# Attention head sums turned in 32x32 blocks by VectorE instead of through TensorE, with a new order of the steps

**Profiler page.** The page is one execution under the profiler, slowest core; times in us unless marked ns, Lnnn a source line. Parts: engine busy times, 40 slices in busy tenths (PEclk is TensorE's granted clock), DMA queues, the critical chain, the costliest instruction groups (busy, mean ns, idle before and its releaser), DMA issues.

```text
span 137.7 us, 3271 instructions; the slowest of 8 cores (133.3 to 137.7 us)
## 1 busy us (share of the span) xinstructions
PE 128.2 (93%) x1292; PEld 95.7 (70%) x1292; DVE 97.9 (71%) x189; ACT 80.1 (58%) x117; POOL 43.4 (32%) x74
## 2 busy tenths in 40 slices
PE   6889899977999989998999899999999999999991
PEld 2258688856677646765666667768778779888981
DVE  6645818895399999958889967726795463586863
ACT  6953465760229345189735944799899743515540
POOL 5493022663004511041320661399251300002000
PEclk9999999996899999999999999999999999999999
DMA  3997597940536400069106100000000000100014
GB/s 93 197 171 228 205 276 248 363 135 30 204 121 186 164 0 0 12 208 301 33 5 124 38 0 5 6 4 5 0 0 5 0 0 0 76 2 5 5 71 152
DMA packets 9870, 12.66 MB, mean 92 GB/s; under 512 B 888, under 2 KB 7552, under 8 KB 9728
## 3 DMA queue, kind: packets, MB, share of 16 engines
q1 hardware_dynamic: 9712, 12.46, 30.3%
q10 hardware_dynamic: 144, 0.00, 0.1%
HBM read 4.98 MB, written 1.05 MB: 44 GB/s over the span
## 4 chain that ended last, share of the span: by engine, by line
PE 70%; DVE 16%; DMA 8%; issue 2%; ACT 2%; POOL 1%; SPq 0%; DVEq 0%; ACTq 0%
PE ring L587 18%; PE ring L561 13%; PE ring L479 9%; DVE rmax L867 9%; PE ring L541 8%; PE ring L504 7%; PE ring L614 5%; DMA mod_sb<-mod_w 4%; DMA xin<-x 4%; DVE rmax L859 3%; PE ring L570 3%; PE ring L516 2%; PE ring L579 2%; PE ring L604 1%; ACT PT L696 1%
## 5 line engine op out<-in xcount | busy, mean ns | idle before, releaser
L696 ACT ACTIVATE PT<-ring 128x1024 f32<-128x1024 f32 x40 | 38.7, 1034 | 2.8 <-PE ring L541 2.6
L867 DVE TENSOR_REDUCE rmax<-ring 128x2 f32<-128x768 f32 (+1 forms) x32 | 32.6, 1085 | 4.1 <-PE ring L516 3.9
L1039 POOL TENSOR_SCALAR_AFFINE_SELECT PT<-PT 128x512 f32<-128x512 f32 (+1 forms) x24 | 19.0, 803 | 37.8 <-ACT PT L696 37.8
L504 PE MATMUL ring<-Ks,Qs 64*128 64x256 f32 (+3 forms) x128 | 20.8, 376 | 3.0 <-DVE rmax L859 1.6
L561 PE MATMUL ring<-PT,Va 128*32 128x256 f32 (+1 forms) x384 | 19.4, 346 | 0.1
L541 PE MATMUL ring<-Qs,Ks 64*128 64x256 f32 (+1 forms) x192 | 18.6, 304 | 0.5 <-ACT PT L696 0.2
L1046 POOL TENSOR_TENSOR rs<-nw,powers 128x2 f32<-128x2 f32 (+1 forms) x9 | 6.4, 711 | 34.4 <-DVE nw L796 34.4
L479 PE MATMUL ring<-hT,qk_sb 128*128 128x256 f32 x64 | 17.0, 418 | 0.2 <-ACT hT L662 0.2
L561 PEld LDWEIGHTS ring<-PT,Va 128*32 128x32 f32 x384 | 12.0, 109 | 6.4 <-ACT PT L696 1.0
L541 PEld LDWEIGHTS ring<-Qs,Ks 64*128 64x128 f32 x192 | 13.2, 186 | 4.0 <-issue 1.9
L504 PEld LDWEIGHTS ring<-Ks,Qs 64*128 64x128 f32 x128 | 11.0, 185 | 7.2 <-issue 4.3
(11 more groups left out here) (83 smaller groups left out, 185.1 us busy)
## 6 DMA issues: line engine op xcount, KB each, us to landing
Ks<-post_area SPq DMA_DIRECT2D x12, 256.0 KB, 3.0
Qs<-post_area SPq DMA_DIRECT2D x12, 256.0 KB, 2.7
xin<-x SPq DMA_DIRECT2D x4, 256.0 KB, 5.0
gated_w<-mod_w SPq DMA_DIRECT2D x1, 1024.0 KB, 7.6
late_sb<-late_w SPq DMA_DIRECT2D x4, 256.0 KB, 4.7
out<-post_area SPq DMA_DIRECT2D x3, 256.0 KB, 2.1
mod_sb<-mod_w SPq DMA_DIRECT2D x1, 512.0 KB, 5.9
gate_sb<-gate_rows SPq DMA_DIRECT2D x2, 256.0 KB, 4.5
```

The costliest lines, as they stand in the source:

```text
L504: mm(ring[:, banks[par], at:at + w], Qs[b][rows, n, q * P:(q + 1) * P], Ks[b][rows, n, 0:w], start=(at == 0), stop=False, skip_group_check ...
L696: fn(PT[:, k % PT_PAIRS, :, :], pair(("score", s, o, v)), ACT.Exp, scale=SCALE).then_inc(taken["act"], 1)
L867: v.tensor_reduce(out=rmax[:, s, qh, n:H:PAIRS], in_=banks[:, :, 0:(qh + 3) * P], axis=AX.X, op=ALU.max)\
L1039: g_.affine_select(out=part, in_=part, compare_op=ALU.is_ge, fill=0.0, base=0, pattern=[[0, 2], [0, heads], [1, P]], channel_multiplier=-1 ...
```

**Timings so far.**

| | before |
|---|---|
| median of 3 runs, us | 139.55 (138.92 to 139.67) |
| profiled execution, us | 139.46 |
| span of its slowest core, us | 137.7 (cores 133.3 to 137.7) |
| PE busy (TensorE matmuls) | 128.2 us, 93% |
| PEld busy (weight loads, overlap PE) | 95.7 us, 70% |
| DVE busy (VectorE) | 97.9 us, 71% |
| ACT busy (ScalarE) | 80.1 us, 58% |
| POOL busy (GpSimd) | 43.4 us, 32% |

**Computes.**

```python
# x (16, 512, 256), 16 heads of 16 features; all float32
mod = (silu(c) @ wmod).reshape(16, 6, 1, 256)      # sa, ca, ga, sb, cb, gb
h = layernorm(x) * (1 + ca) + sa
q, k, v = split(h @ in_proj.T)
attn = softmax(where(causal, q @ k.T / 4, -inf))   # per head
x = x + ga * ((attn @ v) @ out_proj.T)
h = layernorm(x) * (1 + cb) + sb
hp = shift_by_one_token(h)                         # zeros first
r = sigmoid((mu_r * h + (1 - mu_r) * hp) @ W_r.T)
kk = (mu_k * h + (1 - mu_k) * hp) @ W_k.T
x = x + gb * (r * (square(relu(kk)) @ W_v.T))
```

**Change tried.** The head sums leave PSUM by a VectorE transpose in 32x32 blocks (`pv` on VectorE) instead of a ScalarE copy. A new step `heads`, per octet, divides by the sums and turns the result back in 32x32 blocks with VectorE, straight into `aT`. `head_t`, `attn_t`, their TensorE transposes and ScalarE's copies of both are gone, and the output weights keep the reference's row order. The order of steps is kept up to `max 0 0` but for `load 6`, which goes behind `stack 0 1 1`, and is new from there on.

```diff
 xn_t 0 0; mod_t 0; fill 1 1 2; warm 15-16; fill 0 0 3; warm 17-18; fill 0 0 0; warm 19; load 1; load 9; stats1 0 1;
 warm 20; load 3; norm1 0 1; proj 0 1 0; proj 0 0 0; xn_t 0 1; stats1 1 0; norm1 1 0; values 0 0; load 2; proj 0 1 1;
-proj 0 0 1; stats1 1 1; stack 0 1 0; stack 0 0 0; values 0 1; load 6; stack 0 0 1; fill 0 1 3; xn_t 1 0; max 0 0;
-norm1 1 1; stack 0 1 1; max 0 1; fill 0 1 0; fill 0 1 2; max 0 2; proj 1 1 0; xn_t 1 1; max 0 3-4; gate; mod 1; max 0 5;
-fill 1 1 1; stack 1 1 0; max 0 6-7; max 1 0; fill 1 1 3; proj 1 0 0; max_t 0; max 1 1-3; stack 1 0 0; proj 1 1 1;
-values 1 1; max 1 4; score 0 0 0; fill 0 1 1; max 1 5; score 0 0 1; max 1 6; warm 21; score 0 0 2; mask 0 0; max 1 7;
-score 0 1 0; max 1 8-10; load 11; max 1 11; values 1 0; mask 0 1; max 1 12; mask 1 0; score 0 1 1; load 13; max 1 13;
-pv 0 0 0; mask 1 1; max 1 14-15; pv 0 0 1; load 10; score 0 1 2; max 2 0-1; max_t 1; max 2 2-4; proj 1 0 1; max 2 5;
-score 1 0 0-1; pv 0 1 0-1; score 1 0 2; max 2 6; score 1 0 3; stack 1 0 1; head_t 0 0; score 1 0 4; max 2 7;
-score 1 0 5; head_t 0 1; score 1 0 6; max 3 0; stack 1 1 1; score 1 1 0; max 3 1; score 1 1 1; load 12; max 3 2-3;
-score 1 1 2; max_t 2; pv 1 0 0; max 3 4-6; attn_t 0; max 3 7; pv 1 0 1; score 1 1 3; max 3 8; score 1 1 4; gate_load;
-max 3 9; fold 0; score 1 1 5; max 3 10; score 1 1 6; max 3 11; score 2 0 0; max 3 12-13; score 2 0 1; pv 1 1 0-1;
-max 3 14; score 2 0 2; max 3 15; head_t 1 0; out_proj 0; max_t 3; score 2 1 0; mask 2 0; score 2 1 1-2; mod_t 1;
-head_t 1 1; pv 2 0 0-1; attn_t 1; mask 2 1; fold 1; score 3 0 0; stats2 0; score 3 0 1; pv 2 1 0-1; score 3 0 2;
-mask 3 0; norm2 0; score 3 0 3-4; head_t 2 0; out_proj 1; head_t 2 1; score 3 0 5; stats2 1; score 3 0 6; score 3 1 0;
-attn_t 2; xn2_t 0; score 3 1 1; pv 3 0 0-1; score 3 1 2-4; norm2 1; mask 3 1; mix 0; xn2_t 1; out_proj 2; stats2 2;
-rec 0; score 3 1 5-6; key 0; mix 1; norm2 2; pv 3 1 0-1; xn2_t 2; value 0; head_t 3 0-1; finish 0; key 1; attn_t 3;
-mix 2; attn_t 4; rec 1; out_proj 3; stats2 3; value 1; out_proj 4; norm2 3; stats2 4; norm2 4; mix 3; key 2; xn2_t 3;
-rec 2; finish 1; xn2_t 4; mix 4; value 2; key 3; rec 3; key 4; value 3; finish 2; rec 4; finish 3; value 4; finish 4
+proj 0 0 1; stats1 1 1; stack 0 1 0; stack 0 0 0; values 0 1; stack 0 0 1; fill 0 1 3; xn_t 1 0; max 0 0-1; norm1 1 1;
+max 0 2; fill 1 1 3; max 0 3; stack 0 1 1; max 0 4-5; proj 1 1 0; load 6; xn_t 1 1; max 0 6-7; max 1 0-1; fill 0 1 1;
+proj 1 0 0; max_t 0; mod 1; load 13; fill 1 1 1; gate; max 1 2-3; proj 1 1 1; values 1 1; max 1 4; score 0 0 0; max 1 5;
+score 0 0 1; max 1 6; score 0 0 2; max 1 7; score 0 1 0; max 1 8-11; values 1 0; score 0 1 1; max 1 12; stack 1 1 0;
+max 1 13-14; pv 0 0 0; max 1 15; pv 0 0 1; score 0 1 2; fill 0 1 0; stack 1 0 0; max 2 0; stack 1 1 1; max_t 1; max 2 1;
+mask 0 0; max 2 2; pv 0 1 0; max 2 3-4; fill 0 1 2; proj 1 0 1; mask 0 1; score 1 0 0-1; max 2 5; heads 0 0; mask 1 0;
+score 1 0 2; pv 0 1 1; score 1 0 3-4; max 2 6-7; score 1 0 5; load 10; score 1 0 6; max 3 0; stack 1 0 1; score 1 1 0;
+max 3 1; mask 1 1; load 11; score 1 1 1; max 3 2; score 1 1 2; max 3 3; fold 0; max 3 4-5; load 12; pv 1 0 0; max 3 6-7;
+max_t 2; pv 1 0 1; score 1 1 3; max 3 8; score 1 1 4; max 3 9; score 1 1 5; max 3 10; score 1 1 6; max 3 11-12;
+gate_load; max 3 13; score 2 0 0; heads 0 1; pv 1 1 0-1; max 3 14; score 2 0 1; max 3 15; out_proj 0; max_t 3; mask 2 0;
+score 2 0 2; score 2 1 0; mod_t 1; mask 2 1; score 2 1 1; stats2 0; heads 1 0; score 2 1 2; pv 2 0 0; mask 3 0;
+pv 2 0 1; score 3 0 0; heads 1 1; norm2 0; score 3 0 1; fold 1; score 3 0 2; pv 2 1 0-1; score 3 0 3-5; out_proj 1;
+score 3 0 6; score 3 1 0-1; stats2 1; heads 2 0; xn2_t 0; heads 2 1; pv 3 0 0; mask 3 1; pv 3 0 1; score 3 1 2; norm2 1;
+mix 0; score 3 1 3-4; out_proj 2; score 3 1 5; stats2 2; score 3 1 6; heads 3 0; xn2_t 1; mix 1; key 0; rec 0; pv 3 1 0;
+norm2 2; pv 3 1 1; heads 3 1; xn2_t 2; key 1; rec 1; mix 2; out_proj 3-4; stats2 3; value 0; stats2 4; norm2 3-4; key 2;
+value 1; finish 0-1; mix 3; xn2_t 3-4; mix 4; rec 2; value 2; key 3; finish 2; rec 3; key 4; value 3; rec 4; finish 3;
+value 4; finish 4
...
-            plan[opened] = plan[step] = (banks, fills, give(banks, "act"), freed)
+            plan[opened] = plan[step] = (banks, fills, give(banks, "dve"), freed)
...
-        oT = sb("oT", [P, 2, 2, JQ])
+        oT = sb("oT", [P, OCTETS, 2 * JQ])
...
-            def head_t(s, t):
-                bankt = free_bank(("head_t", s, t))
-                wait_taken("pv", s, OCTETS - 1, 1)
-                for g in range(2 * OCTETS):
-                    last = transpose(bankt[:, g * P:(g + 1) * P], oT[:, g // 2, g % 2, t * P:(t + 1) * P], ident[:, :])
-                last.then_inc(filled, 1)
-
-            def attn_t(c):
-                bankt = free_bank(("attn_t", c))
-                st_, t0, nt = CHUNKS[c]
-                for t in range(nt):
-                    wait_taken("head_t", st_, t0 + t)
-                    for e in range(EC):
-                        last = transpose(bankt[:, (e * nt + t) * P:(e * nt + t + 1) * P], attn[:, t0 + t, e * P:(e + 1) * P],
-                                         ident[:, :])
-                last.then_inc(filled, 1)
...
-                wait_taken("attn_t", c)
+                pe.wait_ge(attn_ready, OCTETS * (CHUNKS[c][0] + 1))
...
-            def pv(s, o, par):
-
-                if par == 0:
-                    return
-                act.wait_ge(pv_full, pv_index(s, o, par) + 1)
-                if s > 0:
-                    act.wait_ge(filled, PLAN[("head_t", s - 1, 1)][1])
-                fn(oT[:, o, :, :].rearrange("p a q -> p (a q)"), ring[:, PLAN[("pv", s, o, par)][0][0], :], ACT.Copy)\
-                    .then_inc(taken["act"], 1)
...
-            def attn_t(c):
-                cols, _, n = chunk(c)[3:]
-                bankt, took = full_bank("attn_t", c)
-                if c > 0:
-                    act.wait_ge(filled, PLAN[("out_proj", last_user(c))][1])
-                fn(aT[:, :, cols], bankt[:, 0:EC * n].rearrange("p (e q) -> p e q", e=EC), ACT.Copy).then_inc(took, 1)
...
-            def head_t(s, t):
-
-                bankt, took = full_bank("head_t", s, t)
-                heads = bankt[:, :].rearrange("p (h c) -> p h c", c=CT)
-                v.reciprocal(rec_w[:, t, :], heads[:, :, D]).then_inc(rec_ready, 1)
-                dve.wait_ge(rec_ready, 2 * s + t + 1)
-                if t == 0:
-
-                    for step in ([("xn_t", B - 1, 0), ("xn_t", B - 1, 1)] if s == 0 else [("attn_t", s - 1)]):
-                        dve.wait_ge(filled, PLAN[step][1])
-                v.tensor_tensor(attn[:, t, :].rearrange("p (h d) -> p h d", d=D), heads[:, :, 0:D],
-                                rec_w[:, t, :].unsqueeze(2).to_broadcast([P, H, D]), ALU.mult).then_inc(took, 1)
+            def pv(s, o, par):
+
+                if par == 0:
+                    return
+                dve.wait_ge(pv_full, pv_index(s, o, par) + 1)
+                if s > 0:
+                    dve.wait_ge(attn_ready, OCTETS * (s - 1) + o + 1)
+                v.transpose(oT[:, o, :], ring[:, PLAN[("pv", s, o, par)][0][0], :]).then_inc(taken["dve"], 1)
+
+            def heads(s, o):
+
+                k = OCTETS * s + o + 1
+                dve.wait_ge(taken["dve"], PLAN[("pv", s, o, 1)][2][1])
+                turned = oT[:, o, :].rearrange("p (a i c) -> p a i c", a=2, c=CT)
+                v.reciprocal(rec_w[:, o, :, :], turned[:, :, :, D]).then_inc(rec_ready, 1)
+                if (s, o) == (0, 0):
+                    dve.wait_ge(filled, PLAN[("xn_t", B - 1, 0)][1])
+                dve.wait_ge(rec_ready, k)
+                v.tensor_tensor(attn[:, o, :].rearrange("p (i a d) -> p a i d", a=2, d=D), turned[:, :, :, 0:D],
+                                rec_w[:, o, :, :].unsqueeze(3).to_broadcast([P, 2, JQ // CT, D]), ALU.mult).then_inc(weighted, 1)
+                if s > 0:
+                    dve.wait_ge(filled, PLAN[("out_proj", s - 1)][1])
+                dve.wait_ge(weighted, k)
+                v.transpose(aT[:, o, :], attn[:, o, :]).then_inc(attn_ready, 1)
...
-    ow = a["L0_attn_out_proj_weight"].T.reshape(OCTETS, NP, 2, D, E).transpose(0, 2, 1, 3, 4).reshape(E, E)
-    late = _np.stack([ow, a["L0_ffn_W_r"].T, a["L0_ffn_W_k"].T, a["L0_ffn_W_v"].T])
+    late = _np.stack([a["L0_attn_out_proj_weight"].T, a["L0_ffn_W_r"].T, a["L0_ffn_W_k"].T, a["L0_ffn_W_v"].T])
```

More of the change, by code:

```diff
@@ L95 @@
 TAKEN_BY = {"mod": "dve", "mod_t": "dve", "gate": "act", "xn_t": "act", "proj": "dve", "values": "act", "max": "dve",
-            "max_t": "dve", "score": "act", "head_t": "dve", "attn_t": "act", "out_proj": "dve", "xn2_t": "act", "key": "act",
+            "max_t": "dve", "score": "act", "out_proj": "dve", "xn2_t": "act", "key": "act",
             "rec": "act", "value": "dve"}
@@ L199, in adaln_attention_channel_mix_kernel @@
         Va = [sb(f"Va{b}", [P, TT, H, CT]) for b in range(B)]
```

(14 more changed lines are left out.)

**Predicted.** TensorE was taken to bound the kernel from about 80 us on, with VectorE nearly full too between 50 and 80; 5 less 0.5 less 1.5, about 3 us off 139.55, gave 136.6 us, range 134.2 to 139.8.

**Effect.**

| | before | after |
|---|---|---|
| median, us | 139.61 (138.92 to 140.55) | 135.20 (134.41 to 148.92) |
| profiled execution, us | 139.46 | 135.67 |
| span of its slowest core, us | 137.7 (133.3 to 137.7) | 133.9 (130.6 to 133.9) |
| PE / DVE / ACT busy, us | 128.2 / 97.9 / 80.1 | 121.9 / 106.4 / 73.3 |

The account below looks back on a forecast made before the run.

Parts of the forecast that it names:

- I count nothing for it: Later mod load lets the second quarter's stacks arrive earlier; VectorE's run of maxima behind them unchanged, so no gain counted.
- About 6 us of transposes leave TensorE, 5 of them where it is the limit: Head and attention transposes, about 6 us on the chain of waits; about 5 us should leave the TensorE-bound part.
- VectorE's new passes at 0.69 and 0.42 us: VectorE gains eight 128x512 turns out of PSUM at 0.69 us and eight 128x256 turns at 0.42, 8.9 us together.
- the reciprocal and the multiply stay: In costing VectorE's added work, its reciprocal and multiply were taken to stay, beside 8.9 us of new turns.
- 1.5 us lost in the middle: Ahead of 80 us, 2.9 us of turns fall among the second batch's maxima while TensorE waits for banks: 1.5 us lost.
- 1 to 1.5 us back: In the tail, taking both last output products together leaves TensorE short of work while VectorE normalizes and mixes: 1 to 1.5 us lost.
- 5 and 1 us of transposes: Gains: 5 us leaving the TensorE-bound part, and 1 us of head turns TensorE no longer does ahead of it.
- The rival, VectorE as the limit and about 141 us: VectorE limits the whole middle, delaying maxima, masks and bank releases; TensorE idles at the end; about 141 us; slower has 0.17.

**Why the prediction was right, and where it missed.**

The kernel took 135.20 us, where 136.6 was predicted, within the range, and faster as forecast. The reason that was given, transposes off TensorE, carries a part of it; a second part was counted as nothing, and two terms of the sum were wrong in opposite directions.

**The main cause.** There are two gains. The turns on VectorE together with the new order bring 2.8 us on every core: from a core's first maximum to VectorE's last operation it is 109.5 to 109.9 us before, on the cores whose clock did not fall, and 106.7 to 107.0 after. On core 7, whose clock is full in both, TensorE is busy 5.4 us less over this length and waits 2.6 us more. The later place of the 1 MB load of modulation weights brings the rest: with this load alone moved (and its two users), the kernel took 137.45 us where before took 139.29, and with only the load put back into the kernel after it took 137.67 instead of 135.20.

**The load: "I count nothing for it". This step failed.** The reasoning was that VectorE's run of maxima, behind the transfers that stack the second stage's K and Q, is unchanged. It is, but TensorE waited for these transfers, which were queued behind the load: 1.48 us on the core with the longest span, where the last of them landed at 31.4 us, against 27.9 on a core that did not wait. After that wait its granted clock was at the lower level (1.2 GHz of 2.4) for 3.4 us, a projection took 3.68 us instead of 1.99, and the core was 2.6 us longer. That befell five of eight cores in the profiled execution, and the time is that of the slowest core. The profile's page of the kernel before showed it: two slices of PEclk at 6 and 8. By the Trainium skill, page "TensorE: Matmul & The Clock Gate", section "HAM oscillation — how this bites in real kernels", waits for a DMA can let this clock drop so that the work behind them runs at half rate. The trace agrees: this core's granted clock is 1.00 in the 5 us from 27 us on and 0.66 in the next 5. But the example on that page of the Trainium skill has waits of about 3 to 5 us, and here only 1.10 to 1.48 us lay ahead of the fall.

**About 6 us of transposes leave TensorE, 5 of them where it is the limit: right in size.** By the profile's page TensorE's busy time went from 128.2 to 121.9 us, which includes the matmuls that the lower clock had made longer; on core 7, without that, it is 5.4 us. (The shares from which the 6 us were read, 3% and 2% of 137.7 us, make 6.9.)

**VectorE's new passes at 0.69 and 0.42 us: right.** They took 0.71 and 0.45. But "the reciprocal and the multiply stay" was wrong: the eight multiplies went from 3.4 us in all (0.424 each) to 5.4. Their big operand now comes from SBUF and no longer from PSUM, and some took up to 1.20 us while GpSimd was at work.

**1.5 us lost in the middle, and "1 to 1.5 us back" at the end: both wrong, and they cancel.** At the end nothing was given back: TensorE was busy 10.00 of 10 us between 110 and 120 us, and from the last product with V to VectorE's last operation it is 22.3 us before and 20.9 after (core 7 of each), with TensorE busy 1.5 us less. The transposes that left this part came through whole. Between the first maximum and that point TensorE's busy time fell by 3.9 us (81.3 to 77.4) and only 1.3 came through; its waits grew from 2.5 to 5.1 us. Between 80 and 95 us it is busy 13.19 of 15 us, where before it was 14.94. The trace names 2.5 us of waits for VectorE in this part, 1.4 before; the longest is 0.96 us at 90 us, for the bank that VectorE's new turn has to empty. For ScalarE's exponentials it names 1.3 us, 0.4 before. So an undisturbed core has 5.4 us less 2.6 less nothing, which is 2.8. The prediction's sum, 5 and 1 us of transposes less 1.5 less 1.5, comes to 3, and that the two are so near is luck.

**The rival, VectorE as the limit and about 141 us: it is what happens without the new order.** With the turns and the load moved but the old order kept, the kernel took 141.11 us (before 139.29). Part of that is again a stack that lands late: two groups of head transposes of the first stage, 0.66 us each, had filled TensorE's wait for the last stage's K stack. Without them it waited 1.83 to 2.12 us near 60 us instead of 0.56 to 0.99, and its clock fell for 3.4 or 6.8 us on every core. With this stack issued earlier the kernel still took 140.15 us, through short waits for VectorE and ScalarE (7.9 us in all on a core with full clock, where the kernel after has 5.9) and a dip left on three cores. The prediction treated order and turns as separate items, but neither is a gain alone: the turns cost 3.7 us in the old order (137.45 to 141.11) and bring 5 in the new one, the new order costs 2.7 us with the turns on TensorE (137.45 to 140.15) and brings 5.9 with them on VectorE. (The new order had to be adapted a little to take the old turns, so its own cost is that of one such version.) Which of its many other moves makes the turns pay was not isolated, and stays open.

**What to carry to other kernels.**

Read the clock row before the busy row, and where it dips look for what TensorE waited for just ahead. Whatever delays that step (here a large load ahead of small urgent transfers in one queue) can cost its wait and, behind it, matmuls at half speed, and the slowest core sets the time. Work taken off the limiting engine may have been the filler of a wait (here 1.3 us of transposes), so look at what that engine will wait for in its place, and cost such a move together with its order. And where a time is the maximum over cores, compare undisturbed cores of both kernels first: that splits a gain into what every core has and what only some had to lose.

**What the runs showed of the hardware.**

The granted clock did not follow one wait alone. In the kernel after with the load put back, it fell to its lower level behind waits of 1.59, 2.33 and 3.03 us on three cores, and stayed full behind 2.05 and 2.28 us on two others, at the same step of the same execution. With the turns in the old order, the load moved and the last K stack issued earlier, it fell on three of eight cores near 64 us, though no wait in the 10 us ahead was longer than 0.51 us on any of the eight.

VectorE's multiply with its large operand in SBUF, from the kernel after (VectorE, then GpSimd, on core 7):

```profile
78.11 1.20 DVE L861 TENSOR_TENSOR norm_area<-oT,rec_w 128x256 f32<-128x256 f32 x1
```

```profile
76.51 2.53 POOL L1033 TENSOR_TENSOR gated_w<-late_sb,gate_sb 128x512 f32<-128x512 f32 x2 [9.42 <-DMA gate_sb<-gate_rows]
78.99 1.28 POOL L1017 TENSOR_SCALAR_AFFINE_SELECT PT<-PT 128x1024 f32<-128x1024 f32 x1
```

It took 1.20 us beside GpSimd's work, and ended 0.3 us after GpSimd's two multiplies did; with GpSimd idle, at 110.6 us, the same instruction took 0.42. Beside GpSimd's masks alone it took 0.54, 1.17 and 0.77 us (at 58.9, 85.8 and 97.1 us). By the Trainium skill, page "SBUF — State Buffer", section "SBUF: two separate sides", VectorE with two SBUF inputs and GpSimd reading SBUF share a port pair of which one locks the other out. The trace agrees with that in kind; no run here took GpSimd's work away to show it.
